# Two batches of attention and expert feed-forward: one interleaved stream instead of a feed-forward phase and an attention phase

## The chip, the cores and the metric

The kernel runs on all 8 cores of one Trainium2 chip. Each core takes 2 of the 16 sequences; no core talks to another. A time is the device time in microseconds (us) of the slowest core. A profile is one execution, taken on its slowest core.

## What is computed

`x` is (16, 512, 128) in float32. Everything is kept at about float32 precision.

```python
xn = layernorm(x)
out = x + attention(xn) + ffn(xn)

# attention: 16 heads of 8, ALiBi, causal
q, k, v = xn @ Wq.T + bq, xn @ Wk.T + bk, xn @ Wv.T + bv        # split into heads
scores = q @ k.T / sqrt(8) + slope[h] * (pos_k - pos_q)         # -inf where pos_k > pos_q
attention = (softmax(scores) @ v) @ Wo.T + bo

# ffn: 32 experts of width 64, 8 chosen per token, and one shared expert of width 128
s = sigmoid(xn @ gate_w.T);  choice = s + gate_bias
# the best 2 of 4 groups of experts, then the best 8 experts; weights s / sum * 2.5
ffn = sum_e w_e * down_e(silu(gate_e(xn)) * up_e(xn)) + shared(xn)
```

## The kernel before

All data of a core lie transposed as 128 features by 512 tokens, one such block per sequence ("batch" b = 0, 1).

**Units.** The 32 experts are taken in 16 pairs, and the shared expert is one more: 17 units per batch, 34 in all (`ALL_UNITS`). `project_unit` (L967) makes a unit's gate and up blocks, each with three matmuls of 128x512 in fp32r (a value is split in a rounded and a rest part, L938). `gate` (L466) applies Silu on ScalarE, `hide` (L737) multiplies by up on VectorE, `weigh` (L376) multiplies by the routing weight on GpSimd (not for the shared unit), and `down` (L994) adds the unit's product into `ffn_ps`, which is the bank `sums_ps`. A down is one float32 matmul, which the trace shows as two records. `hidden` is a ring of 17 blocks. The gate and up banks are the four banks of `quad`, two units deep.

**Routing.** `logits`, then `gate_tanh`, then twelve pieces of small VectorE instructions (L665 to L735, some 40 per batch, many followed by a wait of VectorE on itself through `then`), `transpose_weights`, and a DMA to memory and back (`spread_weights`) that puts each weight row over 64 partitions.

**Head groups.** Four heads make a group; 8 groups (`NG`), four per batch. For group n:

- `k_set_apart` and `q_set_apart` copy the keys and queries into blocks that are zero but for one head each (`k_apart`, `q_apart`: 4 x 512 columns; most on GpSimd L410, some on VectorE L763 and ScalarE L570).
- `maxima(n, r)`, r = 0 to 4, makes logits into two banks of `quad` at a time (14 matmuls in all, with the masks of L1024); `maximum` (L772) reduces them on VectorE; `split_maxima`, `turn_maxima` (PE) and `move_maxima` (ScalarE, four copies, L485) put the row maxima into `q_rows`, and only then can `q_set_apart(n)` run.
- `scores(n, p)`, p = 0 to 9, one bank each of the pair `score_pair`; `exponentials` (L552) on ScalarE; `clear_diagonal` (L430) on GpSimd zeroes what is not causal, for kb = 0 to 3.
- `multiply(n, kb)` (L1061) multiplies weights and values into `sums_ps`; it waits for the exponentials of its row of tiles and for `clear_diagonal(n, kb)`. `move_sums`, `turn_sums` and `divide` end the group.

`weights` are the first 16 blocks of `hidden`, and `k_apart` and `q_apart` (two of each) lie in the weight tile `gate_up`. So attention can start only when the feed-forward part has let go of them.

**Order.** Each engine's order is written out. `schedule` (L77) gives the steps k = 0 to 33 of the first phase: from k = 16 on, units alternate with weighing and downs; the tables at L223 to L233 place the transposes, the projections of keys, queries and values, the routing pieces and `maxima(0, ...)` between them. The last downs overlap the first scores (L1160 to L1174). Then comes the second phase, a loop over n (L1175 to L1208): scores of group n, maxima of groups n+1 and n+2, `multiply(n-1, 3)`, and at its end `scores(n, 9)`, `multiply(n, 1)`, `multiply(n, 2)`. The last group is written out (L1209 to L1222) with four banks for the scores. The tail (L1223 to L1230) works in halves.

```python
1198                turn_maxima(n + 1)
1199                scores(n, 8)
1200                if n + 2 < NG:
1201                    maxima(n + 2, 1)
1202                scores(n, 9)
...
1205                multiply(n, 1)
1206                multiply(n, 2)
```

**Queues.** SyncE issues nearly all DMAs: inputs in the order x (batch 0), constants, weight chunk 0, x (batch 1), gate weights, chunks 1 to 4, `wd`, the small attention inputs; then the routing rows and, for each head group, three DMAs of `fill_rows` (L310). `copy_inputs`, `logits`, `turn_maxima`, `turn_sums` and the like share the bank `misc_ps`.

## Time and profile before

| | |
|---|---|
| median of 3 runs | 198.28 us (198.15 to 198.65) |
| the profiled execution | 196.72 us |
| its span on the slowest core | 195.0 us (cores: 192.7 to 195.0) |
| PE busy | 176.7 us, 91% |
| VectorE (DVE) busy | 128.7 us, 66% |
| GpSimd (POOL) busy | 111.6 us, 57% |
| ScalarE (ACT) busy | 103.5 us, 53% |

The span runs from the first to the last instruction; the profiled time is 1.7 us more than the span of its slowest core. Matmuls are pipelined and their ends are modelled, so a matmul's own cost is better read as the distance from its start to the next one's. An idle time in square brackets names what released the engine.

### The profile page before, as it was taken

What the parts mean: (1) busy time and instruction counts of PE and PEld (TensorE: products, weight loads), DVE (VectorE), ACT (ScalarE), POOL (GpSimd) and SP (SyncE); (2) the same over time, 40 slices, a digit from 0 to 9 for tenths busy, and PEclk for the clock granted to TensorE, in tenths of its full rate; (3) what the DMA queues carried; (4) which work ended last, traced back from release to release, by engine and by line L of the source; (5) the groups of instructions that cost most, each with busy time, mean ns of one, the idle gap of its engine ahead of it and who ended that gap; (6) DMA issues with size and microseconds to landing.
All of it is one profiled execution on the core that took longest, in us unless ns stands there. A gap on an engine that the chain in (4) does not pass through costs nothing.

```text
span 195.0 us, 2726 instructions; the slowest of 8 cores (192.7 to 195.0 us)
## 1 busy us (share of the span) xinstructions
PE 176.7 (91%) x872; PEld 107.8 (55%) x872; DVE 128.7 (66%) x263; ACT 103.5 (53%) x203; POOL 111.6 (57%) x117
## 2 busy tenths in 40 slices
PE   5795878997999979999999999999998999998993
PEld 2274545864775646666666554646464557462442
DVE  1439999998533385354585299798888887885202
ACT  2385434563123241312355358787877876877860
POOL 3649411028942999972556717869695949534200
PEclk9998799999999999999999999999999999999999
DMA  4899500079989257992000003031301201000001
GB/s 116 213 300 219 169 2 0 30 208 235 235 201 241 69 174 197 211 219 62 0 0 3 0 0 73 10 63 21 74 6 37 49 0 54 5 0 0 0 3 54
DMA packets 11750, 17.32 MB, mean 89 GB/s; under 512 B 1976, under 2 KB 5432, under 8 KB 11576
## 3 DMA queue, kind: packets, MB, share of 16 engines
q1 hardware_dynamic: 11688, 16.63, 34.5%
q0 software_dynamic: 48, 0.52, 1.2%
q8 instruction: 7, 0.11, 0.2%
q14 instruction: 7, 0.06, 0.1%
HBM read 13.35 MB, written 0.66 MB: 72 GB/s over the span
## 4 chain that ended last, share of the span: by engine, by line
PE 63%; DVE 19%; ACT 7%; issue 4%; DMA 3%; SPq 2%; DVEq 0%; ACTq 0%
PE sums_ps L1006 14%; PE score_pair L1056 10%; DVE gate_up L763 7%; PE sums_ps L1083 6%; PE quad L1035 5%; PE quad L939 5%; PE quad L941 5%; PE quad L940 5%; ACT kq_rows L485 3%; DMA raw<-in_wu 3%; PE quad L1024 3%; PE misc_ps L935 2%; ACT hidden L562 2%; DVE hidden L741 2%; PE score_pair L1035 1%
## 5 line engine op out<-in xcount | busy, mean ns | idle before, releaser
L562 ACT ACTIVATE hidden<-score_pair 128x512 f32<-128x512 f32 x76 | 43.7, 597 | 18.8 <-PE score_pair L1056 16.6
L384 POOL TENSOR_TENSOR hidden<-hidden,raw 128x512 f32<-128x512 f32 x32 | 40.9, 1304 | 13.1 <-DVE hidden L741 10.6
L471 ACT ACTIVATE hidden<-quad 128x512 f32<-128x512 f32 x34 | 20.4, 600 | 50.5 <-PE quad L941 50.4
L741 DVE TENSOR_TENSOR hidden<-quad,hidden 128x512 f32<-128x512 f32 x34 | 23.3, 689 | 27.2 <-PE quad L941 23.9
L939 PE MATMUL quad<-xt_hi,gate_up 128*128 128x512 f32 x66 | 34.4, 521 | 6.0 <-DVE hidden L741 6.0
L786 DVE TENSOR_REDUCE parts<-quad 128x4 f32<-128x1024 f32 x28 | 33.9, 1222 | 8.0 <-PE quad L1035 7.7
L410 POOL TENSOR_TENSOR gate_up<-kq_rows,const 128x512 fp32r<-128x512 f32 x31 | 33.5, 1097 | 3.2 <-ACT kq_rows L485 3.2
L1056 PE MATMUL score_pair<-gate_up,kq_rows 120*128 120x512 f32 (+1 forms) x76 | 31.9, 452 | 3.0 <-DVE gate_up L763 2.7
L1006 PE MATMUL sums_ps<-hidden,wd 128*128 128x512 f32 x68 | 32.8, 592 | 0.0
L434 POOL TENSOR_SCALAR_AFFINE_SELECT hidden<-hidden 128x512 f32<-128x512 f32 x28 | 17.8, 634 | 21.7 <-ACT hidden L562 21.7
L941 PE MATMUL quad<-xt_lo,gate_up 128*128 128x512 f32 x66 | 26.6, 403 | 0.0
L940 PE MATMUL quad<-xt_hi,gate_up 128*128 128x512 f32 x66 | 26.5, 402 | 0.0
L1035 PE MATMUL quad<-gate_up,kq_rows 120*128 120x512 f32 x70 | 23.9, 409 | 0.1
L1056 PEld LDWEIGHTS score_pair<-gate_up,kq_rows 120*128 120x128 f32 (+1 forms) x76 | 13.9, 190 | 16.4 <-ACT hidden L562 6.8
L1083 PE MATMUL sums_ps<-hidden,values 128*32 128x256 f32 (+3 forms) x240 | 21.4, 437 | 0.4 <-ACT hidden L562 0.4
L763 DVE TENSOR_SCALAR gate_up<-kq_rows,const 128x512 fp32r<-128x512 f32 x22 | 19.5, 927 | 2.9 <-ACT kq_rows L485 2.5
L939 PEld LDWEIGHTS quad<-xt_hi,gate_up 128*128 128x128 f32 x66 | 12.7, 193 | 15.5 <-DVE hidden L741 9.3
L1006 PEld LDWEIGHTS sums_ps<-hidden,wd 128*128 128x128 f32 x68 | 12.6, 189 | 7.5 <-issue 4.9
L940 PEld LDWEIGHTS quad<-xt_hi,gate_up 128*128 128x128 f32 x66 | 12.8, 194 | 5.8 <-issue 4.1
L1035 PEld LDWEIGHTS quad<-gate_up,kq_rows 120*128 120x128 f32 x70 | 13.2, 190 | 3.3 <-issue 1.0
L374 POOL TENSOR_TENSOR gate_up<-raw,gate_up 128x512 fp32r<-128x512 f32 (+2 forms) x10 | 10.9, 1114 | 6.4 <-ACT gate_up L450 6.4
L941 PEld LDWEIGHTS quad<-xt_lo,gate_up 128*128 128x128 f32 x66 | 12.7, 192 | 3.0
(138 smaller groups left out, 200.7 us busy)
## 6 DMA issues: line engine op xcount, KB each, us to landing
raw<-wt_rows SPq DMA_DIRECT2D x32, 256.0 KB, 5.0
kq_rows<-kq_split SPq DMA_DIRECT2D x24, 128.0 KB, 3.1
wd<-in_wd SPq DMA_DIRECT2D x1, 1088.0 KB, 12.9
raw<-in_wg SPq DMA_DIRECT2D x3, 256.0 KB, 6.7
raw<-in_wu SPq DMA_DIRECT2D x3, 256.0 KB, 7.9
x_rows<-in_x SPq DMA_DIRECT2D x2, 256.0 KB, 4.8
kq_rows<-in_fixed POOLq DMA_DIRECT2D x1, 512.0 KB, 10.8
out<-result SPq DMA_DIRECT2D x1, 256.0 KB, 2.3
```

The source lines that it names most:

```text
L384: pool.tensor_tensor(slot, slot, spread[:, c % SPREAD_RING, r % CHUNK, :], ALU.mult).then_inc(weighted, 1)
L410: pool.tensor_tensor(out[n % 2][:, j, :], rows[n % GROUPS].bitcast(F32), mask, ALU.mult).then_inc(done, 1)
L562: act.activation(weights[:, kb, :, qb * P:(qb + 1) * P], bank("score", n, p).rearrange("p (j q) -> p j q", j=PER), ACT.Exp).then_inc(score ...
L763: V.tensor_scalar(out[n % 2][:, j, :], rows[n % GROUPS].bitcast(F32), const[:, own + j:own + j + 1], None, ALU.mult).then_inc(done, 1)
L786: V.tensor_reduce(out[:, (4, 5, 3, None, 2)[r], :], ps.rearrange("p i (j k) -> p j i k", j=PER), AX.XY, ALU.max, negate=True).then_inc(don ...
L939: pe.matmul(out, lhs[0], rhs[0], start=True, stop=False)
L940: pe.matmul(out, lhs[1], rhs[0], start=False, stop=False)
L941: return pe.matmul(out, lhs[0], rhs[1], start=False, stop=True)
L1006: pe.matmul(ffn_ps[:, :], wd[:, tile(u)], hidden[:, k % HIDDEN_RING, :], start=u == 0, stop=u == UNITS - 1).then_inc(summed, 1)
L1035: last = pe.matmul(out.rearrange("p (j k) -> p j k", j=PER), q_rows[g][0:ROWS, tile(qb)], k_apart[n % 2][0:ROWS, :, tile(kb)], start=True, ...
L1056: last = pe.matmul(out.rearrange("p (j q) -> p j q", j=PER), k_rows[n % GROUPS][rows, tile(kb)], q_apart[n % 2][rows, :, tile(qb)], start= ...
L1083: last = pe.matmul(out[32 * j:32 * j + 32, (first - start) * P:(end - start) * P], values[:, b, at:at + 32], weights[:, kb, j, first * P:e ...
```

## The change

The two phases become one stream: a prologue with all 17 units of batch 0 (without their downs), then for every head group n an attention part (`a_order`) and a feed-forward part (`f_order`). The 17 units of batch 1 and all 34 downs are spread over the feed-forward parts of groups 0 to 6, the last three downs over group 7.

```diff
-LAG, END_LAG = 15, 2
-DOWN_LAG = 3
+PROLOGUE = UNITS
+F_UNITS = [0, 4, 4, 4, 5, 0, 0]
+F_DOWNS = [1, 4, 4, 4, 4, 8, 6]
+LAST_DOWNS = 3
+A_WEIGHED = [0, 4, 9, 14, 17, 25, 31, 34]
+F_WEIGHED = [0, 6, 11, 16, 21, 28, 34]
+KQ_AFTER, LOGITS_AFTER, VALUES_AFTER = (1, 2), 3, 6
+MAXIMA_AFTER, MAX_TURN_AFTER = (9, 10, 11, 12, 13), 14
+K_APART_AFTER = (7, 7, 8, 8)
+ROUTING_AFTER = (5, 5, 6, 6, 7, 7, 8, 8, 9, 14, 15, 16)
+ROUTING_PER_PART = 4
+def a_order(n):
+    order = ["s0", "m0", "s1", "m1", "s2", "s3", "m2", "s4", "v0", "m3", "s5", "s6", "m4", "v1", "s7", "s8", "v2", "s9"]
...
+def f_order(n):
+    units, downs = len(UNITS_IN[n]), len(DOWNS_IN[n])
+    if n == 0:
+        return ["d0", "turn_max", "xt", "logits", "v3", "kq0", "kq1", "values", "turn_sums"]
+    if not units:
+        return ["d0", "turn_max", "d1", "v3", "d2", "turn_sums"] + ["d%d" % i for i in range(3, downs)]
+    order = ["d0", "turn_max", "u0", "v3", "u1", "d1", "u2", "turn_sums"]
+    for i in range(3, units):
+        order += ["d%d" % (i - 1), "u%d" % i]
+    return order + ["d%d" % i for i in range(units - 1, downs)]
```

Here s is `scores(n, .)`, m is `maxima(n+1, .)`, v is `multiply(n, .)`, d a down, u a unit. Group 7 has no m and no v2 in its list. Groups 0 and 4 also turn the routing weights before s4, group 5 turns the feed-forward sum of batch 0 before s3, group 4 turns and projects the heads of batch 0 (before s5 and s7).

Tiles and banks: `k_apart` and `q_apart` are tiles of their own, one of each instead of two; `weights` are four tiles of their own; the feed-forward sum has the bank `ffn_ps`. The pair `x_ps` replaces `score_pair` and `misc_ps`: scores and all the turns alternate over its two banks in PE's order, each waiting for the use two before it.

GpSimd:

```diff
+            def between(n):
+                k_set_apart(n + 1, (0, 1))
+                q_set_apart(n)
+                k_set_apart(n + 1, (2, 3))
...
+            between(0)
             inverse_deviation(1)
+            for n in range(NG):
+                weighing = list(WEIGHED_A[n])
+                for kb in range(TILES):
+                    if n < NG - 1:
+                        clear_diagonal(n, kb)
+                    for w in weighing[:(2, 2, 1, len(weighing))[kb]]:
+                        weigh(weighing.pop(0))
+                if n < NG - 1:
+                    between(n + 1)
+                    for w in WEIGHED_F[n]:
+                        weigh(w)
```

PE, on the maxima of group n, and VectorE:

```diff
+                if n and r == 0:
+                    done = UNITS_IN[n - 2].stop if n >= 2 else PROLOGUE
+                    pe.wait_ge(gate_free, done)
+                    pe.wait_ge(hidden_full, done)
+                if n == 0 and r:
+                    pe.wait_ge(max_free, R)
...
+                    if n == 0 and o == "m1":
+                        variance(1)
+                    if n == 0 and o == "m3":
+                        normalise(1)
...
+                split_maxima(n + 1)
+                for o in order:
+                    if o[0] == "u":
+                        hide(UNITS_IN[n][int(o[1:])])
+                        if n <= 3:
+                            for _ in range(ROUTING_PER_PART // len(UNITS_IN[n])):
+                                pieces[routed](1)
+                                routed += 1
...
+                    if o == ("xt" if n == 0 else "u1" if "u1" in order else "turn_max"):
+                        q_set_apart(n + 1)
```

ScalarE runs the exponentials of the attention part, and in a feed-forward part, in this order, `move_maxima`, `q_set_apart` (one block), the gates, and `move_sums` where v3 stands. Batch 1 is transposed, projected and given its logits in the feed-forward part of group 0 (in the first phase before). The subtraction `split_qk` moves from GpSimd to VectorE. In the input queue the key and query weights go ahead of chunk 1, x of batch 1 goes behind chunk 4, and `wd` behind the first twelve DMAs of `fill_rows`; the small inputs are packed into fewer DMAs, and the result is added in place. In group 7 the scores have the two banks of `x_ps` in place of four.

## Rows read from the trace of the kernel before

**Rows 1.** The page: span, then busy time of each engine

```profile
span 195.0 us, 2726 instructions; the slowest of 8 cores (192.7 to 195.0 us)
...
PE 176.7 (91%) x872; PEld 107.8 (55%) x872; DVE 128.7 (66%) x263; ACT 103.5 (53%) x203; POOL 111.6 (57%) x117
```

**Rows 2.** Busy time per stretch: stretch, length, PE, PEld, DVE, ACT, POOL, clock, DMA

```profile
0.00:50.00 50.00, 40.23 (x148) 26.60 (x149) 36.21 (x128) 23.77 (x44) 21.94 (x28) 0.97 0.59 152
...
120.00:171.00 51.00, 48.87 (x317) 28.36 (x317) 43.21 (x62) 39.34 (x82) 38.66 (x45) 1.00 0.16 36
```

**Rows 3.** The page: the chain that ended last, by engine

```profile
PE 63%; DVE 19%; ACT 7%; issue 4%; DMA 3%; SPq 2%; DVEq 0%; ACTq 0%
```

**Rows 4.** PE in order of time, first phase: start, length, instruction

```profile
84.94 1.88 PE L1006 MATMUL sums_ps<-hidden,wd 128*128 128x512 f32 x4
...
86.88 0.39 PE L940 MATMUL quad<-xt_hi,gate_up 128*128 128x512 f32 x1
87.12 0.39 PE L941 MATMUL quad<-xt_lo,gate_up 128*128 128x512 f32 x1
```

**Rows 5.** PE in order of time, one head group of the second phase

```profile
130.16 0.50 PE L1056 MATMUL score_pair<-gate_up,kq_rows 128*128 128x512 f32 x1 [0.44 <-DVE gate_up L763]
...
135.09 1.06 PE L1083 MATMUL sums_ps<-hidden,values 128*32 128x512 f32 x8
136.08 0.50 PE L1056 MATMUL score_pair<-gate_up,kq_rows 128*128 128x512 f32 x1
...
138.26 1.42 PE L1083 MATMUL sums_ps<-hidden,values 128*32 128x384 f32 x16
140.12 0.50 PE L1056 MATMUL score_pair<-gate_up,kq_rows 128*128 128x512 f32 x1 [0.44 <-DVE gate_up L763]
```

**Rows 6.** All engines in order of time: what follows the score at 136.08

```profile
136.68 0.60 ACT L562 ACTIVATE hidden<-score_pair 128x512 f32<-128x512 f32 x1 [0.64 <-PE score_pair L1056]
...
137.35 0.64 POOL L434 TENSOR_SCALAR_AFFINE_SELECT hidden<-hidden 128x512 f32<-128x512 f32 x1 [1.33 <-ACT hidden L562]
```

**Rows 7.** Groups by line and form: busy us, mean ns of one, idle before

```profile
L384 POOL TENSOR_TENSOR hidden<-hidden,raw 128x512 f32<-128x512 f32 x32 | 40.9, 1304 | 13.1 <-DVE hidden L741 10.6 <-DMA raw<-wt_rows 2.5
...
L786 DVE TENSOR_REDUCE parts<-quad 128x4 f32<-128x1024 f32 x28 | 33.9, 1222 | 8.0 <-PE quad L1035 7.7 <-PE quad L1024 0.3
L410 POOL TENSOR_TENSOR gate_up<-kq_rows,const 128x512 fp32r<-128x512 f32 x31 | 33.5, 1097 | 3.2 <-ACT kq_rows L485 3.2
...
L741 DVE TENSOR_TENSOR hidden<-quad,hidden 128x512 f32<-128x512 f32 x34 | 23.3, 689 | 27.2 <-PE quad L941 23.9 <-ACT hidden L471 3.0
L471 ACT ACTIVATE hidden<-quad 128x512 f32<-128x512 f32 x34 | 20.4, 600 | 50.5 <-PE quad L941 50.4
L763 DVE TENSOR_SCALAR gate_up<-kq_rows,const 128x512 fp32r<-128x512 f32 x22 | 19.5, 927 | 2.9 <-ACT kq_rows L485 2.5
...
L485 ACT CAST kq_rows<-misc_ps 8x128 fp32r<-8x128 f32 x32 | 8.2, 256 | 0.7 <-PE misc_ps L1046 0.2
```

**Rows 8.** VectorE in order of time, routing of batch 0

```profile
14.90 1.32 DVE L673 TENSOR_TENSOR hi<-choice 128x64 f32<-128x64 f32 x1
...
20.03 0.19 DVE L680 TENSOR_TENSOR lo<-lo2a,lo2b 128x32 f32<-128x32 f32 x1
```

**Rows 9.** GpSimd in order of time, the same stretch

```profile
14.85 4.99 POOL L374 TENSOR_TENSOR gate_up<-raw,gate_up 128x512 fp32r<-128x512 f32 x4 [1.51 <-ACT gate_up L450]
```

**Rows 10.** PE in order of time, the start and around its longest wait

```profile
9.56 0.50 PE L983 MATMUL quad<-xt_hi,gate_up 128*128 128x512 f32 x1 [0.67 <-ACT xt_hi L455]
...
18.23 0.79 PE L939 MATMUL quad<-xt_hi,gate_up 128*128 128x512 f32 x1 [2.10 <-DVE hidden L741]
...
20.53 0.63 PE L941 MATMUL quad<-xt_lo,gate_up 128*128 128x512 f32 x1
```

**Rows 11.** DMA issues: size, median us to landing

```profile
kq_rows<-kq_split SPq DMA_DIRECT2D x24, 128.0 KB, 3.1
```

**Rows 12.** PE in order of time: the last score of the last group

```profile
187.26 0.51 PE L1056 MATMUL score_pair<-gate_up,kq_rows 128*128 128x512 f32 x1
```

More of the change, by code:

```diff
@@ new lines, with running, weighed_in @@
+F_UNITS = [0, 4, 4, 4, 5, 0, 0]
[3 more added lines that the diff above has]
+F_WEIGHED = [0, 6, 11, 16, 21, 28, 34]
+def running(first, counts):
+    ranges = []
+    for count in counts:
+        ranges.append(range(first, first + count))
+        first += count
+    return ranges
+UNITS_IN = running(PROLOGUE, F_UNITS)
+DOWNS_IN = running(0, F_DOWNS + [LAST_DOWNS])
+assert UNITS_IN[-1].stop == ALL_UNITS and DOWNS_IN[-1].stop == ALL_UNITS
+def weighed_in():
+    a, f, done = [], [], 0
+    for n in range(NG):
+        a.append(range(done, A_WEIGHED[n]))
+        done = A_WEIGHED[n]
+        if n < NG - 1:
+            f.append(range(done, F_WEIGHED[n]))
+            done = F_WEIGHED[n]
+    return a, f
@@ new lines, in x_uses @@
+def x_uses():
+    uses = [("xt", 0)]
+    for k in range(PROLOGUE):
+        for w in range(2):
+            if k == KQ_AFTER[w]:
+                uses.append(("kq"[w], 0))
+        if k == LOGITS_AFTER:
+            uses.append(("logits", 0))
+        if k == VALUES_AFTER:
+            uses.append(("values", 0))
+    uses.append(("max", 0))
+    for n in range(NG):
+        for o in a_order(n):
+            if o[0] == "s":
+                uses.append(("score", n, int(o[1:])))
+            elif o[:2] == "wt":
+                uses.append(("wt", int(o[2:])))
+            elif o[:3] == "ffn":
+                uses.append(("ffn", int(o[3:])))
+            elif o in ("heads", "project"):
+                uses.append((o, n // GROUPS - 1))
+        if n == NG - 1:
+            break
+        for o in f_order(n):
+            if o == "turn_max":
+                uses.append(("max", n + 1))
+            elif o == "turn_sums":
+                uses.append(("sums", n))
+            elif o in ("kq0", "kq1"):
+                uses.append(("kq"[int(o[2:])], 1))
+            elif o in ("xt", "logits", "values"):
+                uses.append((o, 1))
+    return uses
@@ new lines, in program @@
+        weights = [held(f"weights{kb}", [P, PER, (TILES - kb) * P]) for kb in range(TILES)]
+        wd = held("wd", [P, WIDE])
+        raw = held("raw", [P, 2 * WIDE])
+        kq_split = held("kq_split", [P, 4, S])
+        wt = held("wt", [TILES * E, B, P])
+        gates = held("gates", [P, 2, E])
+        gate_w, gate_b = gates[:, 0, :], gates[:, 1, :]
+        stats, mean_var = held("stats", [P, TILES, 6]), held("mean_var", [P, TILES, 2])
+        var_eps, rstd = held("var_eps", [P, TILES]), held("rstd", [P, TILES])
@@ L572, in move_sums @@
+                act.activation(weights[kb][:, :, (qb - kb) * P:(qb - kb + 1) * P], x_bank("score", n, p).rearrange("p (j q) -> p j q", j=PER), ACT.Exp).then_inc(freed("score", n, p), 1)
             def move_sums(n):
@@ L897, in _ @@
-            divide(NG - 2)
+            for k in range(PROLOGUE):
+                hide(k)
+                for w in range(2):
+                    if k - 1 == KQ_AFTER[w]:
+                        split_qk(w)
+                if k - 1 == VALUES_AFTER:
+                    move_values(0)
+                for at, piece in zip(ROUTING_AFTER, pieces):
+                    if at == k:
+                        piece(0)
+                if k in MAXIMA_AFTER:
+                    maximum(0, MAXIMA_AFTER.index(k))
+                if k == MAXIMA_AFTER[-1]:
+                    split_maxima(0)
+                if k == MAX_TURN_AFTER + 1:
+                    q_set_apart(0)
@@ L898, in _ @@
+            assert routed == len(pieces)
             for h in range(2):
@@ L1001, in down @@
                 if u:
[L1002 removed]
+                    pe.wait_ge(weighted, routed_before(k + 1))
                 else:
@@ L1082, in multiply @@
                         at = (kb * HEADS + g * PER + j) * (DH + 1)
-                        last = pe.matmul(out[32 * j:32 * j + 32, (first - start) * P:(end - start) * P], values[:, b, at:at + 32], weights[:, kb, j, first * P:end * P],
+                        last = pe.matmul(out[32 * j:32 * j + 32, (first - start) * P:(end - start) * P], values[:, b, at:at + 32], weights[kb][:, j, (first - kb) * P:(end - kb) * P],
                                          start=kb == 0, stop=kb == end - 1)
```

955 lines of the change are left out of this document (417 added, 538 removed).

## The prediction

> **What bounds the kernel now.** I read the page first, then the stretches, then the chain, then PE in order of time, since PE's order is written out by hand on both sides of the change. PE is busy 176.7 of 195.0 us, so 18.3 us of the span are its idle time [rows 1]. By stretches, 9.8 of these lie in the first 50 us; between 120 and 171 us, the head groups, only 2.1 of 51 are idle [rows 2]. The chain is PE for 63% and VectorE for 19% [rows 3]. In the units PE is simply full: fp32r matmuls of 128x512 start 0.23 to 0.24 us apart, so a unit's six take 1.40, and a down's two records start 0.43 apart, 0.86 per down [rows 4]. A head group takes 9.96 us from one first score to the next, of which 0.44 is PE waiting for `q_apart` [rows 5]. So both phases are bound by PE. The reader is to see that the other engines are busier in the second phase (DVE 43.2, ACT 39.3, POOL 38.7 of 51 [rows 2]) but hold PE up for little.
>
> **What the change can bring.** It takes no matmul away. Work on PE stays as it is; only idle time can go, 18.3 us at most, or come. So I walk through PE's new order and count the waits, from t = 0 at the first score of each attention part.
>
> **One attention part.** PE's work is 24 fp32r matmuls by 0.235 = 5.6, v0 1.0 (135.09 to 136.08), v1 and v2 about 1.3 together [rows 5], and about 0.4 for starts after small matmuls: 8.3 us. The waits come from what runs after a score. A score that starts on an idle pipe has its exponential start 0.60 later, the exponential takes 0.60 (0.55 to the next), and `clear_diagonal` starts 0.07 behind it and takes 0.64 [rows 6].
> - v1 stands after m4. s5 and s6 start at 5.4 and 5.6; their exponentials run 5.9 to 7.0; PE is through m4 at 6.5. Wait: 0.5.
> - v2 stands directly behind s7 and s8. s7 starts at 7.8, its exponential ends at 9.0, s8's at 9.55, `clear_diagonal(n, 2)` at 9.65; PE is through s8 at 8.4. Wait: 1.3. Before, `scores(n, 9)` and two matmuls or more of the next maxima stood there; this cover goes.
> - v0 and the two banks of scores: 0.3 in all. The maxima are paced by VectorE's reductions of 1.22 [rows 7], two banks deep; m4's turn comes later than they need.
>
> Sum: 8.3 + 2.1 + 0.1 = 10.5 us.
>
> **One feed-forward part (groups 1 to 3).** Four units 5.6, four downs 3.4, v3, the two turns and starts 1.0: 10.0 us, PE through at 20.5. s9's exponential and `clear_diagonal(n, 3)` are hidden behind d0 and u0 (2.3 us against 1.7). Late next is VectorE. ScalarE runs four copies of 0.26, a block of `q_apart` (about 0.7) and the gate of u0 (0.60) behind the turn at 11.4 [rows 7], so `hide(u0)` ends only at 14.9, and VectorE has been idle. From there it has four hides, 0.69 each, two blocks of `q_apart`, `divide`, and a third of batch 1's routing. GpSimd meanwhile runs, from 11.9, five blocks for `k_apart` and `q_apart` (1.1 each) and two weighings (1.3 each) [rows 7]: busy until 19.9 with hardly a gap.
>
> Here lies the largest term. In the routing of batch 0, a 128x64 VectorE operation took 1.32 us beside GpSimd's four (14.85 to 19.84), and a similar one 0.19 just after they ended [rows 8, 9]. It is held to the end of a GpSimd operation, then the next holds the next; `hide`, which reads a bank, stays at 0.69. The Trainium skill, SBUF — State Buffer, section Who interferes with whom, says that a VectorE instruction with two SBUF inputs, or in a mode with two ports, and GpSimd exclude each other for a whole instruction; this trace agrees. The routing of batch 1 ran before while GpSimd was nearly idle. So between 14.9 and 19.9 VectorE gets only some five small operations and `hide(u1)` done (score_experts 16.2, hide 17.0, pair_off 18.6), then two blocks of `q_apart` to 21.5, `hide(u2)` 22.2, four small ones 23.1, `divide` 23.7, `hide(u3)` 24.4. The next s0 can start at 21.5, and the next m0, which waits for all hides of the part, at 24.45, where PE was ready at 20.8. Groups 1 to 3 take 24.1 to 24.2 us each. Bounds: without any holding VectorE ends before PE and a group takes 20.7; with it 24.2. I take the upper end, since the rows show the holding for this very code; 3.5 x 3 = 10.5 us hang on it.
>
> **The other parts.**
> - Prologue. The first unit starts at 9.6 as before [rows 10]. Work: 17 units 23.8, kq 1.4, logits and values about 1.0 each, maxima 3.3. Waits: 0.9 for gates, since ScalarE rounds weights between them; 2.1 before m0: `split_qk(1)` ends about 22.5, two issues and 3.1 to land [rows 11] give 26.9, and four blocks on ScalarE between two gates end at 30.3, with unit 9 done at 28.2; 1.6 after m0, as group 0's maxima have one pair, free only after `hide`, a routing piece and a reduction; 0.8 for the turn; 2.7 before s0, for q_apart of VectorE behind `hide(15)`. Sum: 9.6 + 30.5 + 8.3 = 48.4.
> - Attention part 0: 10.5, and GpSimd's `inverse_deviation(1)` stands ahead of `clear_diagonal(0, 0)`. It waits for `variance(1)`, behind two reductions on VectorE; everything GpSimd clears is queued behind it, and PE's v0 behind that. `variance` ends 5.7 after s0, the power 1.0 later, the clearing at 7.4, where v0 would start at 3.4: +4.1. 14.6.
> - Feed-forward part 0, no units as cover: turn 1.0, move 2.2, q block 2.9, two copies 4.1, logits 5.1, v3, split, kq 6.9, values 8.2, and the bank of values freed: 9.1, for 5.4 of work.
> - Group 4: attention 12.0 (the extra turn, the heads and their projection; before such a group was 1.1 longer), feed-forward 11.4, hide of the last unit 0.5: 23.9. Group 5: 11.2 + 7.8 = 19.0. Group 6: 10.5 + 6.0 = 16.5.
> - Group 7 to its last score: two banks and the three downs, 10.0. Tail: before, from that score to the end, 195.0 - 187.3 = 7.7 [rows 12]. 17.7.
>
> Moved DMAs: the issues of x and `wd` leave the way of the weights, `wd` lands long before d0, and batch 0's routing rows have some 15 us until group 1: nothing, while that stands. The fewer issues save PE nothing, since ScalarE's roundings between gates are later than the landing.
>
> **The sum.** 48.4 + 14.6 + 9.1 + 72.6 + 23.9 + 19.0 + 16.5 + 17.7 = 221.8 us of span, 26.8 over 195.0. The profiled execution took 1.7 more than its span, and the median is 1.6 above that execution; with both, 225.
>
> **The rivals.**
> - *The holding costs nothing* (GpSimd ends early, or the pieces slip between its operations): 221.8 - 10.5 = 211.3, median 215. For it: two beside one held one sometimes slip through. Against: GpSimd's list in that stretch has no gap. 0.2.
> - *The clock falls too.* After PE's wait of 2.10 us, six matmuls took 18.23 to 21.16, 2.9 us where 1.6 are usual: the lower of two levels, 1.2 GHz [rows 10]. Waits of 1.4 us did not bring it. The new order has some seven waits of 2 us or more: 1.3 x 7 = 9, median 234. 0.17.
> - *The balance wins (faster).* If exponentials and clearing keep up with v1 and v2 and VectorE with the hides, PE is full from the first unit on, and only the ends stay idle, some 6 us of the 18.3: 195.0 - 12 = 183, median 186. The Trainium skill, Perfetto Trace Analysis, section Optimization Strategy, says that regimes with different busiest engines may gain from being interleaved. It decides at v2: if its wait of 1.3 per group and the three of 3.5 are both absent. Against: the busiest engine is PE in both phases, with 2.1 us of 51 to win. 0.04.
> - *About equal*: the waits are half of what I count and the prologue gains what they cost, within 0.3% of 198.3, or slower but below 208: 0.02 and 0.05.
>
> **How the numbers follow.** The forecast case, 216 to 232, has 0.52; with the rivals 0.2 + 0.17 + 0.04 + 0.07 the whole is 1. Range for 8 in 10: 209 (no holding, and the waits of v1 and v2 smaller by 6) to 234 (the clock case's middle). 0.3% is about what a measurement of this kernel can tell from no change: faster 0.04, same 0.02, slower 0.94.
>
> **What the profile of the changed kernel would show.** Right: PE idle near 45 us; before the products of L1061's loop a wait of about 1.3 for the clearing or the exponential, seven times; routing operations of batch 1 well over 1 us beside GpSimd in the feed-forward parts of groups 1 to 3, and the first maxima after them waiting for `hide`; v0 of group 0 waiting 4 us for GpSimd's first clearing; group 0's feed-forward part with PE 3.7 us idle. Wrong: groups 1 to 3 at 20.7 (no holding), an attention part under 9.5 (exponentials covered), or a granted clock below 0.95 of the whole (the clock case). Most likely to make the sum wrong is the prologue, where four queues meet and I followed one order only.

## The result, and the profile after

The changed kernel takes 237.71 us (median of 4 runs, 237.17 to 238.42) against 198.22 for the kernel before (4 runs on the same chip): ratio 1.2009, 95% interval 1.1942 to 1.2076. It is slower by a fifth. The forecast was 225, range 209 to 234: the sign was right, the size was not, and the time lies above the range. Some executions fell into a slower state, in which one die or both run longer; medians and ratios here and below leave them out.

The page of the kernel after: span, busy time, and the chain by engine.

```profile
span 236.7 us, 2735 instructions; the slowest of 8 cores (231.9 to 236.7 us)
...
PE 195.6 (83%) x872; PEld 114.8 (48%) x872; DVE 127.5 (54%) x261; ACT 115.5 (49%) x212; POOL 111.4 (47%) x118
...
PE 51%; DVE 19%; ACT 14%; issue 10%; POOL 3%; DMA 2%; ACTq 0%; DVEq 0%; POOLq 0%
```

The span is 41.7 us longer than before [rows 1]. PE's idle time went from 18.3 to 41.1 us, which is 22.8 of it. The other 18.9 are *busy* time of PE, on the same 872 instructions. In the chain ScalarE went from 7% to 14% [rows 3].

Busy time per stretch of the kernel after, cut at the first score of each head group: the prologue, group 0 (with its feed-forward part), groups 1 to 6, and group 7 with the tail. Columns as in [rows 2]; the column behind POOL is the granted clock of TensorE.

```profile
0.00:53.12 53.12, 42.47 (x150) 29.73 (x150) 32.82 (x86) 26.83 (x49) 19.95 (x26) 0.90 0.48 124
53.12:81.69 28.57, 21.46 (x91) 13.43 (x91) 15.91 (x33) 12.11 (x24) 9.14 (x10) 0.76 0.34 76
81.69:104.11 22.42, 20.63 (x93) 11.75 (x94) 11.87 (x19) 11.45 (x21) 13.77 (x14) 0.92 0.25 62
104.11:128.38 24.27, 19.93 (x96) 11.04 (x94) 15.39 (x34) 12.73 (x22) 13.76 (x14) 1.00 0.31 79
128.38:152.88 24.50, 20.76 (x94) 11.65 (x94) 14.27 (x35) 12.74 (x22) 13.83 (x14) 0.93 0.07 17
152.88:180.30 27.42, 24.02 (x113) 14.57 (x113) 16.07 (x26) 14.21 (x25) 12.97 (x13) 0.94 0.38 89
180.30:201.09 20.79, 17.59 (x83) 8.37 (x81) 10.19 (x14) 9.83 (x19) 13.98 (x14) 1.00 0.27 64
201.09:218.34 17.25, 15.46 (x76) 7.43 (x74) 8.61 (x12) 7.99 (x16) 12.78 (x14) 1.00 0.17 46
218.34:236.70 18.36, 13.31 (x90) 6.85 (x88) 2.41 (x7) 7.58 (x15) 1.20 (x1) 0.95 0.05 15
```

The kernel before had 0.97 in its first 50 us and 1.00 in the stretches behind [rows 2]. Here it is 0.90 in the prologue, 0.76 in group 0 and 0.92 to 0.94 in groups 1, 3 and 4. Busy time by what is missing to 1 gives 42.5 x 0.10 + 21.5 x 0.24 + 20.6 x 0.08 + 20.8 x 0.07 + 24.0 x 0.06 + 13.3 x 0.05 = 14.6 us, against 40.2 x 0.03 = 1.2 before. That is an estimate of the busy time that the lower clock added; what it cost the kernel is another question, since waits take some of it up. With it, 5.5 of the 18.9 us are left. Part of these is how busy time is taken: a matmul that stands alone counts with its whole 0.50, one in a row with the 0.24 to the next, and the new order breaks up more rows.

PE in order of time, kernel after: waits that the prediction had named, and matmuls at the lower clock.

```profile
31.02 0.72 PE L1107 MATMUL x_pair<-k_apart,kq_rows 120*128 120x512 f32 x2 [0.19 <-ACT k_apart L566]
36.04 0.73 PE L1107 MATMUL x_pair<-k_apart,kq_rows 120*128 120x512 f32 x2 [2.85 <-DVE parts L851]
...
53.12 0.50 PE L1125 MATMUL x_pair<-q_apart,kq_rows 128*128 128x512 f32 x1 [2.15 <-DVE q_apart L840]
...
61.04 1.94 PE L1150 MATMUL sums_ps<-weights,values 128*32 128x512 f32 x8 [2.43 <-POOL weights L485]
...
73.97 1.38 PE L1014 MATMUL x_pair<-gates,xt_raw 128*128 128x32 f32 x8 [2.61 <-ACT xt_raw L525]
...
76.89 0.63 PE L1000 MATMUL x_pair<-xt_lo,wqk_hi 128*128 128x512 f32 x1
77.32 0.63 PE L998 MATMUL x_pair<-xt_hi,wqk_hi 128*128 128x512 f32 x1
...
88.56 0.85 PE L1150 MATMUL sums_ps<-weights,values 128*32 128x384 f32 x8 [0.25 <-ACT weights L597]
...
91.39 0.94 PE L1150 MATMUL sums_ps<-weights,values 128*32 128x256 f32 x8 [1.31 <-POOL weights L485]
...
92.86 1.91 PE L1065 MATMUL ffn_ps<-hidden,wd 128*128 128x512 f32 x2
...
106.59 0.70 PE L1107 MATMUL quad<-k_apart,kq_rows 120*128 120x512 f32 x2 [1.68 <-DVE hidden L804]
```

At 76.89 128x512 matmuls start 0.43 apart where they started 0.23 to 0.24 apart [rows 4]: the lower of the two levels, 1.2 GHz, behind a wait of 2.61. At 92.86 a down takes twice its 0.86 [rows 4], behind a wait of only 1.31, which the prediction had put outside the clock case ("waits of 1.4 us did not bring it"). The other seven cores waited the same 1.31 or 1.32 there and kept the full clock: their downs are shown with 1.02, and their granted clock from 86 to 96 us is 1.00. So the length of a wait alone does not tell whether the clock falls behind it. The wait of v2 is there as forecast (1.31), the wait of m0 for the hides of the feed-forward part too (1.68, then 2.19, 1.71, 0.75).

What the forecast had not seen stands on ScalarE. Groups by line, kernel before and kernel after, then ScalarE in order of time in the feed-forward part of group 1.

```profile
L471 ACT ACT_TABLE_LOAD x1 | 1.3, 1283 | 0.0
L562 ACT ACT_TABLE_LOAD x1 | 1.3, 1283 | 0.6 <-PE score_pair L1056 0.6
```

```profile
L543 ACT ACT_TABLE_LOAD x5 | 6.4, 1283 | 0.1
L597 ACT ACT_TABLE_LOAD x5 | 6.4, 1283 | 6.2 <-PE x_pair L1125 6.2
```

```profile
96.10 0.72 ACT L574 ACTIVATE q_apart<-kq_rows,const 128x512 fp32r<-128x512 f32 x1
96.84 1.28 ACT L543 ACT_TABLE_LOAD   x1
98.14 0.60 ACT L543 ACTIVATE hidden<-quad 128x512 f32<-128x512 f32 x1
```

Before, Silu and Exp had a phase each and ScalarE changed its table once between them. Interleaved, it changes to Silu for every feed-forward part with units and back to Exp for the next score: 8 loads more, 1.283 us each, and the first gate of the part waits for one. The Trainium skill, ScalarE: Activation LUTs, section Table sets: the hidden batching unit, says to batch activation calls by set; the trace agrees, with 5 loads on each of the two lines.

VectorE and GpSimd in order of time, kernel after, feed-forward parts of groups 1 and 2: the holding.

```profile
98.84 0.69 DVE L804 TENSOR_TENSOR hidden<-quad,hidden 128x512 f32<-128x512 f32 x1 [8.65 <-ACT hidden L543]
99.45 1.34 DVE L728 TENSOR_SCALAR th<-th 128x128 f32<-128x128 f32 x1
100.83 1.25 DVE L729 TENSOR_TENSOR choice<-th,gates 128x128 f32<-128x128 f32 x1
...
122.56 3.44 DVE L754 TENSOR_TENSOR beats<-group_score 128x12 f32<-128x12 f32 x3
```

```profile
99.41 2.52 POOL L459 TENSOR_TENSOR hidden<-hidden,raw 128x512 f32<-128x512 f32 x2
...
121.48 2.04 POOL L463 TENSOR_TENSOR k_apart<-kq_rows,const 128x512 fp32r<-128x512 f32 x2
123.48 2.51 POOL L459 TENSOR_TENSOR hidden<-hidden,raw 128x512 f32<-128x512 f32 x2
```

Routing operations that take 0.2 to 0.3 alone take 1.25 to 1.34 beside GpSimd, and three of 128x12 took 3.44 together, one GpSimd operation each. VectorE had idled for 8.65 us right before those at 99.45 and 100.83.

### The profile page after: what moved, and what is told of

It is laid out like the page before. It is cut to its first block, busy times and chain, and to the rows that moved or that the text cites. A ratio compares the mean times of both kernels' runs of the same rounds, so it can differ in the third digit from the quotient of the medians.

```text
span 236.7 us, 2735 instructions; the slowest of 8 cores (231.9 to 236.7 us)
## 1 busy us (share of the span) xinstructions
PE 195.6 (83%) x872; PEld 114.8 (48%) x872; DVE 127.5 (54%) x261; ACT 115.5 (49%) x212; POOL 111.4 (47%) x118
## 4 chain that ended last, share of the span: by engine, by line
PE 51%; DVE 19%; ACT 14%; issue 10%; POOL 3%; DMA 2%; ACTq 0%; DVEq 0%; POOLq 0%
PE sums_ps L1150 9%; PE ffn_ps L1065 8%; PE x_pair L1125 8%; PE quad L1107 7%; ACT weights L597 5%; DVE hidden L804 5%; ACT kq_rows L559 2%; PE quad L998 2%; PE quad L1000 2%; PE quad L1083 2%; PE quad L999 2%; DVE parts L851 2%; POOL weights L485 2%; DMA x_rows<-in_x 2%; DVE beats L754 1%
## 5 line engine op out<-in xcount | busy, mean ns | idle before, releaser
L597 ACT ACTIVATE weights<-x_pair 128x512 f32<-128x512 f32 x80 | 45.5, 597 | 63.3 <-PE x_pair L1125 56.5
L485 POOL TENSOR_SCALAR_AFFINE_SELECT weights<-weights 128x512 f32<-128x512 f32 x28 | 17.8, 637 | 68.1 <-ACT weights L597 68.1
L804 DVE TENSOR_TENSOR hidden<-quad,hidden 128x512 f32<-128x512 f32 x34 | 23.3, 687 | 41.1 <-ACT hidden L543 37.4
L1125 PE MATMUL x_pair<-q_apart,kq_rows 120*128 120x512 f32 (+1 forms) x80 | 36.2, 493 | 3.9 <-DVE q_apart L840 2.2
L463 POOL TENSOR_TENSOR k_apart<-kq_rows,const 128x512 fp32r<-128x512 f32 x28 | 29.3, 1068 | 18.8 <-PE x_pair L1083 18.8
L1150 PE MATMUL sums_ps<-weights,values 128*32 128x256 f32 (+3 forms) x240 | 24.2, 477 | 13.4 <-POOL weights L485 10.2
L1065 PE MATMUL ffn_ps<-hidden,wd 128*128 128x512 f32 x68 | 34.7, 609 | 0.0
L1107 PE MATMUL quad<-k_apart,kq_rows 120*128 120x512 f32 x70 | 26.7, 448 | 6.5 <-DVE hidden L804 6.5
L1125 PEld LDWEIGHTS x_pair<-q_apart,kq_rows 120*128 120x128 f32 (+1 forms) x80 | 15.5, 200 | 20.8 <-issue 8.8
L1107 PEld LDWEIGHTS quad<-k_apart,kq_rows 120*128 120x128 f32 x70 | 13.7, 207 | 19.1 <-issue 12.0
L840 DVE TENSOR_SCALAR q_apart<-kq_rows,const 128x512 fp32r<-128x512 f32 x16 | 12.8, 841 | 8.8 <-ACT kq_rows L559 8.7
```

The lines of the kernel that those rows point to most:

```text
L463: pool.tensor_tensor(out[:, j, :], rows.bitcast(F32), mask, ALU.mult).then_inc(done, 1)
L597: act.activation(weights[kb][:, :, (qb - kb) * P:(qb - kb + 1) * P], x_bank("score", n, p).rearrange("p (j q) -> p j q", j=PER), ACT.Exp). ...
L804: V.tensor_tensor(slot, up_ps[k % 2], slot, ALU.mult).then_inc(hidden_full, 1)
L1065: pe.matmul(ffn_ps[:, :], wd[:, tile(u)], hidden[:, k % HIDDEN_RING, :], start=u == 0, stop=u == UNITS - 1).then_inc(summed, 1)
L1107: last = pe.matmul(out.rearrange("p (j k) -> p j k", j=PER), q_rows[g][0:ROWS, tile(qb)], k_apart[0:ROWS, :, tile(kb)], start=True, stop=q ...
L1125: last = pe.matmul(out.rearrange("p (j q) -> p j q", j=PER), k_rows[n % GROUPS][rows, tile(kb)], q_apart[rows, :, tile(qb)], start=True, s ...
```

## The experiments

Differences in us are of medians; the ratio to the kernel before comes with its interval. Fifteen kernels ran: single causes taken away, then together, with two controls on the kernel before; the last three measure the clock. Experiments 1, 2, 4, 5 and 13 to 15 ran on one chip, 3 and 6 to 8 on another, 9 to 12 on a third; the kernel before, which ran beside each, took 197.8 to 198.3 us, so a difference of a few tenths of a us between two of them says nothing.

**1. v2 behind the first down** (`a_v2`).

```diff
-    order = [..., "s7", "s8", "v2", "s9"]
+    order = [..., "s7", "s8", "s9"]
...
-    order = ["d0", "turn_max", "u0", ...
+    order = ["d0", "v2", "turn_max", "u0", ...
```

> The changed kernel with multiply(n, 2) taken from between s8 and s9 and put behind the first down of the feed-forward part, for n = 0 to 6; nothing else. Theory of the in-order wait (my step on v2): the 1.3 us wait for the clearing goes in all seven groups, since s9, the down (1.2 us together) and the end of the pipe cover it; 7 x 1.2 = 8 us faster than the changed kernel, about 229. Rival (ScalarE and VectorE set the pace of groups 1 to 3 whatever PE does): only groups 0, 4, 5 and 6 gain, 4 to 5 us, about 233. If neither holds and the wait only moves to the turn of the maxima, no change.

Measured: 230.31 us, ratio 1.1577 (1.1476 to 1.1677), 7.4 below the changed kernel. PE in order of time:

```profile
91.31 0.50 PE L1125 MATMUL x_pair<-q_apart,kq_rows 128*128 128x512 f32 x1 [0.51 <-ACT weights L597]
...
92.60 0.64 PE L1150 MATMUL sums_ps<-weights,values 128*32 128x256 f32 x8
```

v2 waits no more; s9, in its place, waits 0.51 for the exponential two scores before. The seven waits of v2 in the changed kernel (1.25, 1.31, 1.31, 1.32, 0.69, 1.32, 1.31) add up to 8.5, so a wait was worth nearly its size.

**2. Batch 1's routing pieces out of the hides** (`a_routing`): the four of a part right behind `split_maxima`.

```diff
                 split_maxima(n + 1)
+                if 1 <= n <= 3:
+                    for _ in range(ROUTING_PER_PART):
+                        pieces[routed](1)
+                        routed += 1
...
                         hide(UNITS_IN[n][int(o[1:])])
-                        if n <= 3:
-                            for _ in range(ROUTING_PER_PART // len(UNITS_IN[n])):
-                                pieces[routed](1)
-                                routed += 1
```

> The changed kernel with the four routing pieces of batch 1 per group (n = 1 to 3) moved from behind the hides to directly behind split_maxima, where VectorE is idle for 8 us and GpSimd has little to do. Theory of the holding: in groups 1 to 3 the hides no longer stand behind held routing operations, the wait of the first maxima (2 us each) and the late unit go, 3 x 2.5 = 7 to 8 us faster than the changed kernel, about 230, and no routing operation takes over 1 us. Rival (the table loads and ScalarE's list make the hides late, the routing only fills VectorE's waits): under 3 us, above 235.

Measured: 229.91 us, ratio 1.1584 (1.152 to 1.1649), 7.8 below. VectorE in order of time, the same piece as above:

```profile
90.11 0.22 DVE L728 TENSOR_SCALAR th<-th 128x128 f32<-128x128 f32 x1
90.36 0.29 DVE L729 TENSOR_TENSOR choice<-th,gates 128x128 f32<-128x128 f32 x1
...
97.30 0.69 DVE L804 TENSOR_TENSOR hidden<-quad,hidden 128x512 f32<-128x512 f32 x1 [4.41 <-ACT hidden L543]
```

The pieces now fill a part of VectorE's idle 8.65 us, and 4.41 remain. The largest term of the forecast was real: 10.5 counted, 7.8 given back. But the 7.8 are not the holding alone: PE's busy time fell with it from 195.6 to 189.6 us, and the clock of the profiled core is 1.00 from 81 us on, where the changed kernel had 0.92 to 0.94 in groups 1, 3 and 4. What the holding costs at the full clock, no run shows.

**3. The same on the other side** (`b_routing`): the kernel before, its batch 0 pieces moved to later steps, away from GpSimd's long operations.

```diff
-((0, 0, 1, 1, 3, 3, 4, 5, 6, 6, 7, 8),
+((4, 4, 5, 5, 6, 6, 7, 7, 8, 8, 9, 9),
```

> The kernel before with the routing pieces of batch 0 at k = (4, 4, 5, 5, 6, 6, 7, 7, 8, 8, 9, 9) instead of (0, 0, 1, 1, 3, 3, 4, 5, 6, 6, 7, 8), so fewer of them meet GpSimd's splitting of the weights. If the holding of VectorE's small operations, and the lower clock after the wait that it makes, cost the kernel before its idle PE between 16 and 21 us, this gains 2 to 4 us: 195 to 196. Rival: the held operations only move to k = 4 and 5, where GpSimd still splits, and the routing row comes late for the transposed weights at k = 10: within 1 us of 198.3, or slower.

Measured: 199.82 us against 198.1, ratio 1.0164 (1.0074 to 1.0254): slower, as the rival said. VectorE in order of time, then PE's waits in the first 50 us, here and in the kernel before:

```profile
19.84 0.22 DVE L673 TENSOR_TENSOR hi<-choice 128x64 f32<-128x64 f32 x1
```

```profile
PE misc_ps L960 <- DVE w_row L735: 4.6, 1, 4.6
PE quad L939 <- DVE hidden L741: 3.1, 4, 1.6
```

```profile
PE quad L939 <- DVE hidden L741: 6.0, 5, 2.1
PE misc_ps L960 <- DVE w_row L735: 0.8, 1, 0.8
```

The operation that was held for 1.32 [rows 8] takes 0.22, and PE's waits for `hide` fall from 6.0 to 3.1. But the routing weights come later, and PE waits 4.6 for them where it waited 0.8. Here holding was worth only what stood behind the held engine.

**4. Without the table switches** (`a_exp`), and **5.** its control on the kernel before (`b_exp`).

```diff
-act.activation(hidden[:, k % HIDDEN_RING, :], gate_ps[k % 2], ACT.Silu)
+act.activation(hidden[:, k % HIDDEN_RING, :], gate_ps[k % 2], ACT.Exp)
```

> The changed kernel with the gate's Silu replaced by Exp, so this part of the feed-forward result is another function; the attention is as it was. It takes the switches between the two function tables out: 11 loads of 1.28 us on ScalarE become 2 or 3. Theory of the table loads (not in my prediction): the hides of groups 1 to 4 come 1.3 us earlier and the first exponentials of groups 2 to 5 too, 5 to 9 us faster than the changed kernel, about 230. Rival (the holding): VectorE comes to its routing earlier but is held to the same end of GpSimd's list, so groups 1 to 3 gain nothing and only group 4 does: 1 to 2 us, about 236.

> The kernel before with the same replacement of Silu by Exp, as the control: it has 3 table loads and would have 2, so at most 1.3 us faster than before by the theory of the table loads (one load, near 106 us, where PE has downs to do, so rather 0). If Exp were a cheaper function in the gate the 34 gates would show it, and this kernel would gain more than 1.3 us.

Measured: 233.77, ratio 1.1765 (1.1675 to 1.1856), 3.9 below the changed kernel: less than the 5 to 9 of the theory, more than the rival's 1 to 2. The control took 198.01, ratio 0.9976 (0.9927 to 1.0025), no change. So the function costs nothing, the alternation does. ScalarE in order of time in the feed-forward part of group 1, now without a load:

```profile
94.15 0.72 ACT L574 ACTIVATE q_apart<-kq_rows,const 128x512 fp32r<-128x512 f32 x1
94.89 0.60 ACT L543 ACTIVATE hidden<-quad 128x512 f32<-128x512 f32 x1
```

**6. `inverse_deviation(1)` behind the second clearing** (`a_rstd`).

```diff
             between(0)
-            inverse_deviation(1)
...
                         clear_diagonal(n, kb)
+                    if n == 0 and kb == 1:
+                        inverse_deviation(1)
```

> The changed kernel with GpSimd's inverse_deviation(1) moved behind clear_diagonal(0, 1); nothing else. Theory of the queue (my step on group 0): the first product of group 0 no longer waits 2.4 us for GpSimd's first clearing, 3 to 4 us faster than the changed kernel, about 234.5. Rival (the wait moves: VectorE's variance and normalising hold the reductions back, and the transposes of batch 1 come too late): under 1 us, about 237.

Measured: 234.09, ratio 1.185 (1.1758 to 1.1943), 3.6 below. v0 of group 0 starts without a wait, 5.44 behind its s0 where it was 7.92.

**7. Idle matmuls in three waits** (`a_fill`): ten ahead of m1 in the prologue, eight ahead of group 0's s0, eight ahead of its v0, into the bank `sums_ps`.

```diff
+            def fill(count):
+                for _ in range(count):
+                    pe.matmul(sums_ps[:, :], xt_hi[:, 0, 0:P], wg_hi[:, 0:S], start=True, stop=True)
```

> The changed kernel with extra fp32r matmuls of 128x512, whose result is overwritten, in three of PE's waits: 10 before the second maxima of the prologue, 8 before the first score, 8 before the first product of group 0. They add 26 x 0.235 = 6.1 us of work that lies in waits of 2.2 to 2.9 us. Theory of the clock: after each wait PE now goes on at 2.4 GHz instead of 1.2, which costs the changed kernel about 1.5 us each; the first 65 us of all cores show a granted clock near 1.0 from 36 us on, and the time is 3 to 4 us shorter, about 234. Rival (the lower clock in these stretches is hidden by other engines' waits, or comes whatever PE does): same time or up to 2 us longer, 238 to 240.

Measured: 234.34, ratio 1.1868 (1.1774 to 1.1961), 3.4 below, though PE has more to do. In the profiled execution the clock of the cores was 0.963 to 0.985, where it had been 0.924 to 0.957; over all executions its mean went from 0.951 to 0.973.

**8. The three moves together** (`a_three`: 1, 2 and 6).

> The changed kernel with three edits together: multiply(n, 2) behind the first down, the routing pieces of batch 1 directly behind split_maxima, inverse_deviation(1) behind clear_diagonal(0, 1). The result is the full one. The first two alone gave 7.8 us each. If the causes are separate the three add up: 237.7 - 7.8 - 7.8 - 3.5 = 218.6. Rival (they share one path, with ScalarE's list and its table loads next behind both): about 224.

Measured: 219.8, ratio 1.1143 (1.1059 to 1.1226), 17.9 below; the singles add up to 18.8. Busy time per stretch, groups 1 to 3:

```profile
76.30:95.98 19.68, 18.92 (x94) 10.99 (x94) 17.20 (x30) 11.46 (x21) 14.01 (x14) 1.00 0.26 62
95.98:116.87 20.89, 19.74 (x95) 11.00 (x94) 15.37 (x32) 12.63 (x22) 13.95 (x14) 1.00 0.42 100
116.87:137.75 20.88, 19.73 (x96) 11.02 (x94) 15.88 (x33) 12.64 (x22) 13.97 (x14) 1.00 0.09 20
```

20.5 us per group, and a clock of 1.00 that no edit aimed at. The forecast had 20.7 for a group without holding, but with v2's wait of 1.3 still in it; without that it would have been 19.4, so about 1 us per group is more than it counted.

**9. and 10. The table loads in this version**: taken away (`a_all`, Exp for Silu) or called early by one-element activations (`c_tab`).

```diff
+                    if o == "s9" and n < NG - 1 and len(UNITS_IN[n]):
+                        act.activation(table_spare[:, 0:1], const[:, C_POW:C_POW + 1], ACT.Silu)
...
                         gate(UNITS_IN[n][int(o[1:])])
+                        if int(o[1:]) == len(UNITS_IN[n]) - 1:
+                            act.activation(table_spare[:, 1:2], const[:, C_POW:C_POW + 1], ACT.Exp)
```

> The three moves of a_three together, and Exp in place of Silu in `gate` (L543), so that the gates and the exponentials share one table; the gates' values differ from the reference's, the amount of work does not. In the changed kernel alone this replacement gave 3.9 us. Theory one, the table loads stand on the path whatever else waits there (a load of 1.28 in front of each first gate and each first exponential of groups 1 to 4): the same 4 us again, 219.8 - 4 = 215.8, between 214.8 and 217. Theory two, in the changed kernel the loads cost only because they made the held VectorE later, and with the routing pieces gone from there the slack of VectorE takes them: under 1.5 us, 218.5 to 220.

> The three moves of a_three, Silu kept, and two one-element activations per group that call the other table early: Silu behind the exponential of s9, Exp behind the last gate of a feed-forward part. The loads stay in number (11) but stand where ScalarE has time. Theory one, a load costs by its place in front of the first gate and the first exponential only: as much as a_all gains, 215.5 to 217. Rival, the engine has no idle time to hide them, since the copies of the turned maxima and the block of q_apart stand behind the early load and move with it: no gain, 219 to 220.5. A result half way says that one of the two loads per group (that of Exp, in front of s0, where ScalarE idles) is hidden and that of Silu (in front of the maxima's copies) is not.

Measured: 217.6, ratio 1.1019 (1.0968 to 1.107), and 217.77, ratio 1.103 (1.0981 to 1.1079). They are 2.2 and 2.1 below `a_three`, between the two theories. Since `a_all` gains no more, `c_tab` is not the case of one load hidden and one not: hiding them is worth as much as having none, and that is about 2 here. ScalarE in order of time, `c_tab`: the load of Exp now runs between the last gate and the first exponential.

```profile
94.95 0.60 ACT L545 ACTIVATE hidden<-quad 128x512 f32<-128x512 f32 x1 [2.09 <-PE quad L1006]
95.57 1.28 ACT L668 ACT_TABLE_LOAD   x1
96.86 0.20 ACT L668 ACTIVATE table_spare<-const 128x1 f32<-128x1 f32 x1
96.97 0.58 ACT L599 ACTIVATE weights<-x_pair 128x512 f32<-128x512 f32 x1
```

**11. and 12. On top of `c_tab`**: the 26 idle matmuls (`c_tab_fill`), then also one routing piece of the prologue later, `ROUTING_AFTER` with 14 in place of 9 (`c_take`).

> c_tab, and the 26 idle matmuls of a_fill in the waits of PE in the prologue and ahead of v0 of group 0, written to the bank sums_ps that is not in use there. In the changed kernel they gave 3.4 us and raised the granted clock from 0.94 to 0.97. Theory one, this gain is the clock in the prologue and part 0, which the other moves do not touch: 3 to 3.5 us below c_tab, about 212.5 if that is at 216. Theory two, inverse_deviation(1) had been the wait in which the clock fell, and without it the filling gives 1.5 us or less.

> c_tab_fill, and the routing piece that stands on VectorE in front of group 0's second maxima (step 9) goes behind the last maxima (step 14). In the changed kernel m1 of group 0 waits 2.85 us for VectorE, where I had counted 1.6; the piece takes about 0.8 to 1.3 of that. Theory one, the wait shrinks by it and the prologue with it: 0.5 to 1 us below c_tab_fill. Rival, the prologue ends with q_apart, behind the pieces, on VectorE, so that a piece moved inside it changes nothing: within 0.3 us, or slower.

Measured: 216.68, ratio 1.0987 (1.0922 to 1.1052), and 216.46, ratio 1.0936 (1.0863 to 1.1009). Neither step, 1.1 and 0.2, is told from nothing: the intervals overlap, and so do the times. The profiled core of `c_tab_fill` shows the full clock in the prologue and group 0's first score at 49.83 (52.09 in `c_tab`), 2.3 us earlier. Only 1.1 of it arrive at the end, against 3.4 in experiment 7, as theory two had it; where the rest is lost was not looked at.

**13. Idle matmuls in all repeated waits of the changed kernel** (`d_fill`): the 26 of `a_fill`, and 74 more by the lines below. Those ahead of v2 and of the logits first wait until a bank of `quad` is free to write to.

```diff
+                    if 1 <= n <= 4 and o == "m0":
+                        fill(7)
+                    if n < NG - 1 and o == "v2":
+                        R = (n + 1) * NM + NM - 1
+                        pe.wait_ge(max_free, R)
+                        fill(5, max_ps[(R - 1) % 2][:, 0, :])
...
                     elif o == "logits":
+                        pe.wait_ge(max_free, 2 * NM)
+                        fill(11, max_ps[0][:, 0, :])
                         logits(1)
```

> The changed kernel with idle matmuls (128x512, fp32r, 0.235 us each at the full clock) in all of its repeated waits: the 26 of a_fill, 11 ahead of the logits of the feed-forward part of group 0 (wait of 2.61, granted clock there 0.71), 7 ahead of m0 of groups 1 to 4 (waits of 0.75 to 2.19), 5 ahead of v2 of groups 0 to 6 (waits of 1.3). a_fill alone gave 3.4 us. Theory one, the miss of the forecast (14.9 us of span) is for the most part the lower clock, which the windows of the changed kernel show at 0.71 to 0.94 in the prologue, in both parts of group 0 and in groups 1, 3 and 4: the clock goes to 0.99 and the time to 229 to 231, that is 7 to 9 us below the changed kernel. Theory two, the clock costs only what a_fill gave back, and the parts of the groups are bound by the queues of VectorE and GpSimd, which run at the same pace whatever PE does: 233.5 to 235.5.

Measured: 231.85, ratio 1.1756 (1.1678 to 1.1833), 5.9 below the changed kernel: between the two theories. Busy time per stretch (prologue, group 0, group 1), then PE in order of time in group 1:

```profile
0.00:50.36 50.36, 43.57 (x167) 29.66 (x167) 32.08 (x86) 26.57 (x49) 19.80 (x26) 1.00 0.52 130
50.36:75.35 24.99, 21.57 (x114) 13.70 (x115) 15.83 (x33) 12.12 (x24) 9.16 (x10) 1.00 0.38 87
75.35:97.85 22.50, 22.12 (x105) 13.29 (x105) 11.87 (x19) 11.46 (x21) 13.83 (x14) 1.00 0.20 51
```

```profile
75.66 1.78 PE L1215 MATMUL sums_ps<-gate_up 128*128 128x512 f32 x7
```

The clock is 1.00 in these and in all later stretches. PE's busy time is 206.4 us, and without the 100 idle matmuls, 23.5 us by 0.235 each, 182.9: of the 18.9 us more than before, 12.7 go with the clock, and 6.2 stay. Prologue and group 0 are 2.8 and 3.6 us shorter; groups 1 to 3 together are as long as in the changed kernel (71.3 against 71.2), although their clock rose. In groups 2 and 3 that fits theory two: PE still waits for VectorE, 0.42 and 1.13 in the maxima of group 2 behind its idle matmuls, 1.11 for a hide. Group 1 does not decide it: the changed kernel has no wait at its m0, so the seven idle matmuls at 75.66, 1.6 us, are work added there, and they may hide what the clock gave. So what `d_fill` gives back is the clock's worth less what the filling itself costs.

**14. The same, with Exp for Silu** (`d_both`).

> d_fill, and Exp in place of Silu in `gate` (its values differ from the reference's), which alone gave 3.9 us: the two terms that the forecast left out, both taken away. If they are independent: d_fill - 4. If together they are the miss (237.7 against 225): 224 to 227. If the gain of either was mostly the other's (the load is a wait, and the clock falls after waits): within 2 us of d_fill.

Measured: 230.5, ratio 1.1669 (1.1612 to 1.1725): 1.3 below `d_fill`, the third of the three outcomes named. With the clock kept up, the table loads are worth 1.3 us, not 3.9. The rest of the 3.9 fits the clock: in `a_exp`'s stretches it is 1.00 from 89 us on, and PE is busy for 190.0 us in place of 195.6.

**15. `c_take` with idle matmuls in group 0's feed-forward part** (`d_last`).

> c_take, with the idle matmuls of the prologue and of group 0 and 11 more ahead of the logits in the feed-forward part of group 0, the one stretch where c_take still shows a granted clock of 0.84 (21 us, 17.3 busy). If the clock is back there: 17.3 x 0.16 = 2.7 us at most, and 1 to 2.5 below c_take, 214 to 215.5. Rival: that part is bound by ScalarE's copies and PE's own order, and nothing moves, 216 to 217. In neither case the kernel before is reached (198).

Measured: 215.38, ratio 1.0897 (1.084 to 1.0954), 1.1 below `c_take`, though the two intervals overlap; from 50 to 75 us the clock is 1.00 where `c_take` had 0.86. This is the best interleaved version, and it still takes 9% longer than the kernel before.

## Why the prediction was wrong

By stretches (forecast; after; `d_fill`, at full clock, with its idle matmuls in it; `a_three`), in us:

| stretch | forecast | after | d_fill | a_three |
|---|---|---|---|---|
| prologue | 48.4 | 53.1 | 50.4 | 52.8 |
| group 0, both parts | 23.7 | 28.6 | 25.0 | 23.5 |
| groups 1 to 3 | 72.6 | 71.2 | 71.3 | 61.5 |
| group 4 | 23.9 | 27.4 | 26.9 | 24.9 |
| group 5 | 19.0 | 20.8 | 20.8 | 20.2 |
| group 6 | 16.5 | 17.3 | 17.3 | 16.6 |
| group 7 and tail | 17.7 | 18.4 | 18.4 | 18.4 |
| span | 221.8 | 236.7 | 230.0 | 217.8 |

- **The step that failed: "Work on PE stays as it is".** PE's busy time went from 176.7 to 195.6 us. The forecast kept the full clock in its sum and put the fall in a rival with 0.17, as one of several ways; it came together with everything else. It was not priced at 0 for a lack of rows: the kernel before showed one wait of 2.10 and six slow matmuls behind it [rows 10], and the walk then counted seven waits of 2 us or more in the new order. Five came (2.85, 2.15, 2.43, 2.61, 2.19), and on the profiled core the clock was down behind each, but also behind one of 1.71 and one of 1.31, and not behind one of 1.68. The idle matmuls bring the span from 236.7 to 230.0, 6.7 of the 14.9 us missed (5.9 by the medians); since the filling itself costs something, the clock is worth rather more, and the rival had said 9 for it. A cost that follows from the waits one has just counted belongs in the sum, not beside it.
- **A step that was missing: ScalarE's table.** The walk listed ScalarE's work of a feed-forward part (four copies, a block, the gate) and left out that Silu and Exp now alternate. The price was to be had: the kernel before shows a load at its first Silu and one at its first Exp, 1.283 us each. Taking the loads out was worth 3.9 us in the changed kernel, 1.3 with the idle matmuls in it, and 2.2 behind the three moves.
- **Terms that were too small.** In `d_fill` 8.2 us are left, the 1.3 of the table loads among them: +2.0 in the prologue, +1.3 in group 0, +3.0 in group 4, +3.3 in groups 5 to 7, and 1.3 less in groups 1 to 3. The prologue's listed waits add up to 8.1, not to the 8.3 of its sum, and their order was wrong: 0.19 before m0 where I had 2.1, 2.85 before m1 where I had 1.6. Group 4 has m0's wait for the hides of group 3 (1.71, which the forecast had counted in group 3), and two waits of 0.45 and 0.55 on the banks of `x_pair`, which the extra turns and the projection share with the scores. The rest was not taken apart.
- **v1 and v2.** v2's wait of 1.3 is there in six of seven places (1.25 to 1.32), with 0.69 in group 4, and moving v2 was worth 7.4 us. v1 waits 0.25, not 0.5.
- **VectorE held by GpSimd.** Right in kind and place; 24.2 per group was forecast and 22.4, 24.3 and 24.5 came. Group 1 is shorter since no hides stand ahead of its own m0; that wait moved on into group 4. Moving the pieces was worth 7.8, not 10.5, with the clock's part in it. The Trainium skill, SBUF — State Buffer, section Who interferes with whom, gives the exclusion for two-input and two-port instructions; the rows at 99.45 and 100.83 agree, one of each kind. The rival that it costs nothing (0.2) did not come.
- **`inverse_deviation(1)` ahead of the clearing.** v0 waited 2.43, where 4.1 was forecast; worth 3.6 with what follows from it.
- **Feed-forward part 0**: 11.9 us against 9.1. Its matmuls ran 0.43 apart; filled, both parts of group 0 miss by only 1.3.
- **The balance wins** (0.04, on the rule of the Trainium skill, Perfetto Trace Analysis, section Optimization Strategy): did not come. Both phases had the same busiest engine, PE, so there was little idle time to gain, and even in the best version the kernel stays above the one before.
- **The range.** Its top was the middle of the clock case taken alone. The case that came was the forecast with the clock on top *and* an unlisted term, and the range had no room for two at once.

Where the last 17 us of `d_last` over the kernel before lie stays open: waits in the prologue and in the attention parts are left in it, and no run took these away.

## What to carry to other kernels

Here one engine, PE, led both phases, and interleaving them only added places at which it waits. Before interleaving, check which engine leads each phase, and list for each engine what the alternation itself costs (ScalarE's table at each change of function, here 8 loads of 1.283 us) and what now runs side by side that did not (VectorE's small operations beside GpSimd's long ones). And read a wait of TensorE twice: once for its length, once for the matmuls behind it, which here often ran 0.43 apart in place of 0.24.

## What the runs showed of the hardware that I had not expected

- Work added to TensorE made the kernel faster: 100 idle matmuls gave 5.9 us, with the granted clock of the cores in the profiled execution from 0.924 to 0.957 up to 0.99 to 1.00.
- The same wait of 1.31 us, at the same place of the program, was followed by the lower clock on one core and by the full clock on the seven others of the same execution.
- Three VectorE operations of only 128x12 took 3.44 us beside GpSimd's operations of 1.02 to 1.26 each; that is 1.15 each, hardly less than the 1.25 and 1.34 of two operations of 128x128.
- A one-element activation calls a table as well as a full one: 1.28 for the load and 0.20 for itself, and the next exponential started without a load of its own.
- The gain of two removals was not their sum: 3.9 us for the table loads and 5.9 for the idle matmuls alone, 7.2 together. Each of them alone had raised the clock.
